# Two graph layers: most of each incidence tile is transposed by DMA instead of by TensorE

## The edit

Layer 1 is written anew, without loops. ScalarE now copies columns 0 to 1535 of an `inc` tile to `row_hi` in row layout, VectorE subtracts to `row_lo`, and one DMA transpose for each turns them into three quarters of `t_hi` and `t_lo`. The last 512 columns still take four transposes on TensorE, and one group on ScalarE and VectorE. `inc` is written over `adj` in a ring of five slots, and a slot is loaded again when the low parts of its tile are done. There are three `t_hi`/`t_lo` pairs, the product runs two tiles behind the transposes, and x1, v and y follow one tile later than before. At the start the weights are loaded after `x` and `adj` tile 2, and the first product waits for the DMA transposes of tile 0. Layer 2 computes the same; three v/y products and two small transposes now stand in its first scores.

```diff
...
-    RING = 4
+    ROW = N - BANK
+    LAST = NG - 1
+    RING = 5
+    TURNS = 3
     QK_SCALE = 1.0 / (2.0 * float(np.sqrt(D)))
...
         adj_s = sb("adj_s", [P, RING, N])
-        score = adj_s[:, RING - 2, :]
-        sign = sb("sign", [P, N], BF16)
-        mask = sb("mask", [P, N], BF16)
-        inc = [sb(f"inc{i}", [P, N]) for i in range(2)]
-        prob = [adj_s[:, RING - 1, :], inc[0][:, :]]
+        adj2_s = [adj_s[:, (NT + 0) % RING, :], adj_s[:, (NT + 1) % RING, :]]
+        score = adj_s[:, (NT + 2) % RING, :]
+        prob = [adj_s[:, (NT + 3) % RING, :], adj_s[:, (NT + 4) % RING, :]]
+        mask = [sb(f"mask{i}", [P, N], BF16) for i in range(2)]
+        row_hi = [sb(f"row_hi{i}", [P, N], F16) for i in range(2)]
+        row_lo = [sb(f"row_lo{i}", [P, N], F16) for i in range(2)]
         count = sb("count", [P, 2])
         head_r = sb("head_r", [P, 2])
-        t_hi = [sb(f"t_hi{i}", [P, NT, P], F16) for i in range(2)]
-        t_lo = [sb(f"t_lo{i}", [P, NT, P], F16) for i in range(2)]
-        deg = sb("deg", [P, 1])
+        t_hi = [sb(f"t_hi{i}", [P, NT, P], F16) for i in range(TURNS)]
+        t_lo = [sb(f"t_lo{i}", [P, NT, P], F16) for i in range(TURNS)]
+        deg = sb("deg", [P, NT])
         count_parts = sb("count_parts", [P, 2, 2])
-        deg_parts = sb("deg_parts", [P, 2, NG])
         deg_r = sb("deg_r", [P, NT])
...
+        turned_lo = [sem(f"turned_lo{i}") for i in range(2)]
         prod_done = sem("prod_done")
         deg_r_done = sem("deg_r_done")
         z_done = sem("z_done")
...
+            def load_adj1(n):
+
+                if n >= RING:
+                    sp.wait_ge(row_lo_done, n - RING + 1)
+                    sp.wait_ge(last_lo_done, n - RING + 1)
+                sp.dma_start(adj_s[:, n % RING, :], adj_rows[n, :, :]).then_inc(adj_loaded[n % RING], 16)
+
+            def load_adj2(t):
+
+                if t < 2:
+                    sp.wait_ge(row_lo_done, NT + t - RING + 1)
+                    sp.wait_ge(last_lo_done, NT + t - RING + 1)
+                else:
+                    sp.wait_ge(score_done, (t - 1) * NG)
+                sp.dma_start(adj2_s[t % 2], adj_rows[t, :, :]).then_inc(adj_loaded[(NT + t % 2) % RING], 16)
+
+            def turn_inc_hi(m):
+
+                if m >= TURNS:
+                    sp.wait_ge(prod_done, m - TURNS + 1)
+                sp.wait_ge(row_hi_done, m + 1)
+                sp.dma_start_transpose(t_hi[m % TURNS][:, 0:LAST * LANES, :],
+                                       row_hi[m % 2][:, 0:ROW]).then_inc(turned_hi[m % 2], 16)
+
+            def turn_inc_lo(m):
+
+                sp.wait_ge(row_lo_done, m + 1)
+                sp.dma_start_transpose(t_lo[m % TURNS][:, 0:LAST * LANES, :],
+                                       row_lo[m % 2][:, 0:ROW]).then_inc(turned_lo[m % 2], 16)
+
+            def turn_prob(t):
+
+                b = t % 2
+                sp.wait_ge(prod_done, NT + max(t - 1, 0))
+                sp.wait_ge(row_hi_done, NT + t + 1)
+                sp.dma_start_transpose(t_hi[b][:, :, :], row_hi[b][:, :]).then_inc(turned_hi[b], 16)
+                sp.wait_ge(row_lo_done, NT + t + 1)
+                sp.dma_start_transpose(t_lo[b][:, :, :], row_lo[b][:, :]).then_inc(turned_lo[b], 16)
+
...
+            load_adj1(2)
             sp.dma_start(bq_s[:, :], bq).then_inc(w_loaded, 16)
             for name, src in ((wq_s, wq), (wk_s, wk)):
                 sp.dma_start(name[:, :, :], src.rearrange("(k p) d -> p k d", p=P)).then_inc(w_loaded, 16)
             sp.dma_start(bk_s[:, :], bk).then_inc(w_loaded, 16)
-            load_x(0)
-            load_x(1)
-            load_halves(1)
-            load_x(2)
...
+            turn_inc_lo(0)
             sp.dma_start(wv_s[:, :, :], wv_t.rearrange("(k p) d -> p k d", p=P)).then_inc(wv_loaded, 16)
             sp.dma_start(bv_s[:, :], bv).then_inc(wv_loaded, 16)
-            sp.wait_ge(adj_loaded[1], 16)
-            load_adj1(3, 3)
-            with sp.Fori(RING, NT - RING + 1, RING) as n:
-                for slot in range(RING):
-                    load_adj1(n + slot, slot)
-            def turn_prob(t, b):
-
-                sp.wait_ge(prod_done, t + (NT - 1))
-                sp.wait_ge(p_hi_done, t + 1)
-                sp.dma_start_transpose(t_hi[b][:, :, :], p_hi[b][:, :]).then_inc(pt_hi_loaded[b], 16)
-                sp.wait_ge(p_lo_done, t + 1)
-                sp.dma_start_transpose(t_lo[b][:, :, :], p_lo[b][:, :]).then_inc(pt_lo_loaded[b], 16)
-
-            for b in range(2):
-                load_adj2(b, b, first=True)
+            load_adj1(4)
+            turn_inc_hi(1)
+            for s in range(1, NT):
+                turn_inc_lo(s)
+                if s - 1 + RING < NT:
+                    load_adj1(s - 1 + RING)
+                if s + 1 < NT:
+                    turn_inc_hi(s + 1)
             for t in range(2):
-                load_adj2(t + 2, t)
-                turn_prob(t, t)
-            for t in range(2, NT - 2):
-                load_adj2(t + 2, t % 2)
-                turn_prob(t, t % 2)
-                store_out(t - 2, t % 2)
-            for t in range(NT - 2, NT):
...
+            def product_group(p, t, g, right):
 
                 for j in range(g * LANES, (g + 1) * LANES):
-                    for a, (left, c) in enumerate(((t_hi[b], 0), (t_hi[b], D), (t_lo[b], 0))):
-                        last = nc.tensor.matmul(ps_o[b][:, 0:D], left[:, j, :], right[:, j, c:c + D],
+                    for a, (left, c) in enumerate(((t_hi[t], 0), (t_hi[t], D), (t_lo[t], 0))):
...
+            def inc_transposes(n):
+
+                pe.wait_ge(inc_done, n + 1)
+                if n >= 2:
+                    pe.wait_ge(last_lo_done, n - 1)
+                for i in range(LANES):
+                    c = ROW + i * P
+                    last = nc.tensor.transpose(ps_s[n % 2][:, i * P:(i + 1) * P], adj_s[:, n % RING, c:c + P],
+                                               ident[:, :])
+                last.then_inc(trans_done, 1)
+
...
-            def layer1_step(t, b, trans=((0,), (1,), (2,), (3,)), prod=True, vy=1, early_xt=True, late_xt=None):
-
...
+            def inc_product(m, g):
+
+                if g == 0:
+                    pe.wait_ge(turned_hi[m % 2], turned_count(m, m % 2))
+                    pe.wait_ge(turned_lo[m % 2], turned_count(m, m % 2))
+                    if m >= 2:
+                        pe.wait_ge(z_done, m - 1)
+                if g == LAST:
+                    pe.wait_ge(last_lo_done, m + 1)
+                product_group(m % 2, m % TURNS, g, x_split)
 
             pe.wait_ge(ident_ready, 1)
+            inc_transposes(0)
...
+            for s in range(2, NT + 2):
+                inc_product(s - 2, 0)
+                if s < NT:
+                    inc_transposes(s)
+                inc_product(s - 2, 1)
+                if s >= 4:
+                    x1_transpose(s - 4)
+                if s >= 5:
+                    v_y_product(s - 5)
+                inc_product(s - 2, 2)
+                inc_product(s - 2, 3)
...
                     qk_chunk(t, b, c)
                 prob_product(t - 2, b)
 
-
+            x1_transpose(NT - 2)
+            v_y_product(NT - 3)
+            qk_chunk(0, 0, 0, first=True)
+            qk_chunk(0, 0, 1, first=True)
+            x1_transpose(NT - 1)
             v_y_product(NT - 2)
-            pe.wait_ge(lo_done, NT * NG)
-            qk_chunk(0, 0, 0, first=True)
-            x1_transpose(NT - 1, 1)
-            for c in range(1, NG):
-                if c == NG - 1:
-                    pe.wait_ge(xt_lo_done, NT)
-                qk_chunk(0, 0, c, first=True)
+            qk_chunk(0, 0, 2, first=True)
+            pe.wait_ge(y_kept, (NT - 2) * KD)
+            pe.wait_ge(xt_lo_done, NT)
+            qk_chunk(0, 0, 3, first=True)
             v_y_product(NT - 1)
-
-            for c in range(NG):
-                qk_chunk(1, 1, c)
+            for t in range(1, 3):
+                for c in range(NG):
+                    qk_chunk(t, t % 2, c)
+            pe.wait_ge(v_lo_done, NT)
             pe.wait_ge(y_kept, NT * KD)
-            pe.wait_ge(v_lo_done, NT)
-            with pe.Fori(2, NT - 1, 2) as t:
+            prob_product(0, 0)
+            layer2_step(3, 1)
+            with pe.Fori(4, NT - 1, 2) as t:
                 for b in range(2):
                     layer2_step(t + b, b)
             for b in range(2):
...
-            def mask_tile(n, b):
-
-                act.wait_ge(inc_done, n)
+            def mask_tile(n):
+
+                b = n % 2
+                act.wait_ge(adj_loaded[n % RING], loaded_count(n))
+                act.wait_ge(inc_done, n - 1)
+                nc.scalar.activation(mask[b][:, :], adj_s[:, n % RING, :], ACT.Sign).then_inc(sign_done, 1)
                 act.wait_ge(sign_done, n - 1)
-                nc.scalar.activation(mask[:, :], sign[:, :], ACT.Relu,
+                act.wait_ge(count_done, n)
```

(234 more changed lines are left out.)

328 lines of the change are left out of this document (110 added, 218 removed).

## The computation

```python
def _layernorm(x, axis=-1, eps=1e-05):
    m = jnp.mean(x, axis=axis, keepdims=True)
    v = jnp.var(x, axis=axis, keepdims=True)
    return (x - m) / jnp.sqrt(v + eps)

# x: (2048, 256) f32, adj: (2048, 2048) f32, about 0.4% of it not zero, all >= 0
def _L0_gnn_ref(cur, incidence_m):
    head = (incidence_m > 0).astype(incidence_m.dtype)
    head = head / jnp.maximum(jnp.sqrt(jnp.sum(head * head, axis=-1, keepdims=True)), 1e-12)
    inc = incidence_m + head
    return (inc @ cur) / jnp.sum(inc, axis=-1, keepdims=True)

def _L1_gnn_ref(x, spatial, edge, Wq, bq, Wk, bk, Wv, bv):
    q = x @ Wq.T + bq
    k = x @ Wk.T + bk
    v = x @ Wv.T + bv
    a = q @ k.T * (1.0 / jnp.sqrt(q.shape[-1])) + spatial + edge
    return softmax(a, axis=-1) @ v

x = _layernorm(x + _L0_gnn_ref(x, adj))
return _layernorm(x + _L1_gnn_ref(x, adj, adj, Wq, bq, Wk, bk, Wv, bv))
```

## Where the time went without the edit

| What | Before |
|---|---|
| median of 3 runs | 339.28 us (337.61 to 339.47) |
| the profiled execution: time / span of its profile | 337.65 us / 335.8 us |
| busy over the span: PE, DVE, ACT, POOL | 93%, 73%, 54%, 15% |
| first and last product matmul of layer 1 that reads `t_hi` | start at 16.5 us and 156.6 us |
| first product matmul of layer 2 | 177.2 us |
| one group of 512 columns, PSUM to `t_hi` (ACT) / to `t_lo` (DVE) | 595 ns / 685 ns |
| `inc` from mask and `adj`, 128 x 2048 (DVE) | 2412 ns |
| DMA transpose of 128 x 2048 float16 (layer 2), issue to landing | median 3.7 us |

### Profiler output for the unedited kernel

The page is one execution under the profiler, slowest core; times in us unless marked ns, Lnnn a source line. Parts: engine busy times, 40 slices in busy tenths (PEclk is TensorE's granted clock), DMA queues, the critical chain, the costliest instruction groups (busy, mean ns, idle before and its releaser), DMA issues.

```text
span 335.8 us, 7247 instructions
## 1 busy us (share of the span) xinstructions
PE 313.1 (93%) x2524; PEld 242.6 (72%) x2524; DVE 245.5 (73%) x564; ACT 180.6 (54%) x258; POOL 50.1 (15%) x90
## 2 busy tenths in 40 slices
PE   0799998999999999999989999999999999999974
PEld 0588787999998988998537766677666776667763
DVE  3899898888888888956567777666876668766561
ACT  1656898888888888543344444442244432344400
POOL 1111225222222222212000000000000000000010
PEclk9999999999999999999999999999999999999998
DMA  6963334333333333300278999897769888693560
GB/s 205 385 271 126 127 125 147 125 121 132 113 122 122 125 125 125 126 0 0 67 192 198 276 232 251 227 245 185 224 193 245 218 209 209 192 245 86 141 143 31
DMA packets 77136, 55.65 MB, mean 166 GB/s; under 512 B 67776, under 2 KB 72768, under 8 KB 73280
## 3 DMA queue, kind: packets, MB, share of 16 engines
q1 hardware_dynamic: 77120, 55.45, 57.2%
HBM read 36.57 MB, written 2.10 MB: 115 GB/s over the span
## 4 chain that ended last, share of the span: by engine, by line
issue 52%; PE 33%; DVE 6%; DMA 3%; ACT 2%; SPq 1%; POOL 1%; POOLq 0%; DVEq 0%; ACTq 0%
PE ps_o L385 20%; PE ps_s L378 7%; DMA adj_s<-in_adj 3%; PE ps_t L412 3%; PE ps_t L419 2%; DVE inc L697 2%; DVE x_split L775 1%; ACT mask L547 1%; DVE t_lo L707 1%; DVE inc L793 1%; PE ps_t L397 1%; POOL rstd L310 1%; ACT t_hi L553 1%; ACT sign L541 1%; DVE mask L782 0%
## 5 line engine op out<-in xcount | busy, mean ns | idle before, releaser
L385 PE MATMUL ps_o<-v_split,t_hi 128*128 128x256 f16 x512 | 84.7, 273 | 2.1 <-DMA t_lo<-p_lo 2.0
L385 PE MATMUL ps_o<-x_split,t_hi 128*128 128x256 f16 x480 | 81.7, 273 | 0.2 <-DVE t_lo L707 0.2
L385 PE MATMUL ps_o<-v_split,t_lo 128*128 128x256 f16 x256 | 69.8, 273 | 0.0
L385 PE MATMUL ps_o<-x_split,t_lo 128*128 128x256 f16 x240 | 65.4, 273 | 0.0
L385 PEld LDWEIGHTS ps_o<-v_split,t_hi 128*128 128x128 f16 x512 | 50.0, 98 | 11.3 <-DVE z L715 2.3
L707 DVE TENSOR_TENSOR t_lo<-ps_s,t_hi 128x512 f16<-128x512 f32 x64 | 43.3, 685 | 16.5 <-ACT t_hi L553 16.5
L385 PEld LDWEIGHTS ps_o<-x_split,t_hi 128*128 128x128 f16 x480 | 46.3, 98 | 6.1 <-DVE t_lo L707 0.8
L310 POOL TENSOR_TENSOR rstd<-var_eps,minus_half 128x1 f32<-128x1 f32 x32 | 20.3, 634 | 198.2 <-DVE var_eps L722 198.2
L495 PE MATMUL ps_s<-xt_hi,yt_hi 128*128 128x512 f16 x128 | 48.5, 379 | 1.4 <-DVE chunk_max L889 1.4
L495 PE MATMUL ps_s<-xt_lo,yt_hi 128*128 128x512 f16 x128 | 48.5, 379 | 0.0
L495 PE MATMUL ps_s<-xt_hi,yt_lo 128*128 128x512 f16 x128 | 48.5, 379 | 0.0
(11 more groups left out here) (90 smaller groups left out, 431.9 us busy)
## 6 DMA issues: line engine op xcount, KB each, us to landing
adj_s<-in_adj SPq DMA_DIRECT2D x30, 1024.0 KB, 5.5
adj_s<-in_adj SPq DMA_DIRECT2D x4, 512.0 KB, 6.7
xs<-in_x SPq DMA_DIRECT2D x4, 512.0 KB, 8.1
out<-out_t SPq DMA_DIRECT2D x16, 128.0 KB, 2.4
wq_s<-in_wq SPq DMA_DIRECT2D x1, 256.0 KB, 5.6
wk_s<-in_wk SPq DMA_DIRECT2D x1, 256.0 KB, 5.6
wv_s<-in_wv_t SPq DMA_DIRECT2D x1, 256.0 KB, 9.8
t_hi<-p_hi SPq DMA_TRANSPOSE x16, 3.7
```

The source lines that it names most:

```text
L385: last = nc.tensor.matmul(ps_o[b][:, 0:D], left[:, j, :], right[:, j, c:c + D], start=(j == 0 and a == 0), stop=(j == NT - 1 and a == 2))
```

## Timing with the edit

Slower: a run takes 3.2% more time than it did.

| | Before | Changed |
|---|---|---|
| median | 338.44 us (337.48 to 339.47, 4 runs) | 349.15 us (348.22 to 349.73, 4 runs) |
| ratio | | 1.0319, 95% interval 1.0288 to 1.035 |
| profiled execution: time / span | 337.65 / 335.8 us | 349.22 / 347.4 us |
| first product matmul of layer 1 | 16.5 us | 27.0 us |
| last one of layer 1 | 156.6 us | 164.0 us |

The kernel became 3.2% slower; 328 us had been forecast. Layer 1 ends 7.4 us later, the seam between the layers is 1.7 us longer (22.3 against 20.6), and layer 2 is 2.5 us longer (155.8 against 153.3).

A forecast was written before the change was run, and what follows sets the result against it. TensorE was taken to bound both layers. A layer 1 tile falls from 8.7 to 7.7 us, 14 us over 14 tiles; with start and seam, 339 less 11 is 328 us, range 319 to 338 us.

The forecast's parts named there:

- What the change removes: Layer 1 tile: three of four inc transpose groups, 0.43 us each, leave TensorE, 1.3 us a tile, 8.7 to 7.4 us.
- chained waits will take part of the gain: Layer 1 tile: all engines end near 7.4 us, so waits make it 7.7 us; 14 us gained over 14 tiles.
- The rival named in the forecast, the DMA queue: Layer 1: DMA transposes and 1 MB loads in one queue need 8.7 us or more a tile, 343 us; slower 0.11.
- 6.9 us of DMA a tile: Layer 1 DMA: two transposes at three quarters, 3.8 us, with one adj load of about 3.0 us.
- The start gives nothing: Layer 1 start: first product at about 24 instead of 16.5 us, behind loads and two transposes; last ends near 145, not 157.
- At the seam 1 to 2 us more: Between the layers: the later v and y products cost 1 to 2 us more.
- layer 2 keeps its bound: Layer 2: TensorE stays the bound, busy 139.97 of 140 us before the change.

## Afterwards

### Why the prediction was wrong

**What the change removes was right.** The forecast took 1.3 us a tile off TensorE, three groups of four float32 transposes at 0.43 us, and said 7.4 us of work a tile would be left. With the low part of v moved ahead in VectorE's order, the kernel ran its tiles in 7.53 us with TensorE busy 19.90 of 20 us. The kernel before needed 8.64 us (its sixth and fifteenth product start at 63.7 and 141.5 us).

**The failed step: "chained waits will take part of the gain", 7.7 us a tile.** The forecast added the work of each engine and took the largest, 7.4 us, with 0.3 us for waits. The tile took 9.03 us, and this is the main cause of the slowdown. The queues of three engines formed a ring: TensorE's v product waited for the low part of v of the tile before; VectorE had that behind the last inc subtraction; that waited for ScalarE's high part of the same group; and ScalarE reached this only after 7.0 us of work that had itself begun by waiting for the v product. So ScalarE's 7.0 us without a gap and 2.0 us on VectorE and TensorE stood one behind the other. With the v low part ahead of the subtractions, and nothing else changed, the kernel took 337.37 us instead of 349.15, ratio to the kernel before 0.9957 (0.9928 to 0.9987), and layer 1's last product started 13.7 us earlier (150.3 instead of 164.0 us). The ring could have been seen in the code: in VectorE's old order the low part of v stands after the second of four group subtractions, in the new one behind all of the step's subtractions.

**The rival named in the forecast, the DMA queue, was not the cause.** For the slow side the forecast named transposes and 1 MB loads in one queue, 8.7 us or more a tile, and 343 us. That number lies nearer to the 349.15 us than the 328 does, but not by its mechanism. With seven eighths of the loads left out from tile 5 on, the DMA share fell from 0.82 to 0.57 and the tile still took 9.03 us; with the ring open the queue ran at 1.15 and did not hold TensorE. The forecast's 6.9 us of DMA a tile was itself too low: share times tile time gives 7.4 us (0.82 x 9.03) and, with seven eighths of the load left out, 5.1 us (0.57 x 9.03). By an estimate from these two, a load takes 2.6 us (3.0 forecast) and the two transposes 4.8 us (3.8 forecast). In the first tiles the queue does count: leaving out the loads from tile 5 on brought the ends of the fourth to sixth product 1.1 to 1.5 us forward.

**"The start gives nothing" was too kind.** The forecast let the first product begin at 24 us, behind the loads and two transposes, and counted on no further loss: the last one of layer 1 was to end near 145 us. The second transpose landed at 24.6 us (issued at 20.0, 4.7 us to landing), but the first product began at 27.0, after a wait of 2.1 us for the last low parts of x, which stand in VectorE's queue behind the low part of the first tile. With the ring open the last product of layer 1 ended at 150.7 us. The traces have these ends of products in layer 1:

| | fourth | last | the twelve tiles between |
|---|---|---|---|
| kernel before | 53.1 us | 157.0 us | 103.8 us |
| changed kernel | 62.1 us | 164.4 us | 102.3 us |
| changed, v low part moved ahead | 62.2 us | 150.7 us | 88.5 us |

The new start costs 9.0 us, with the ring or without. The twelve tiles behind it earn 15.3 us when the ring is open, and 1.5 us when it is closed. Two edits at the start, each on top of the open ring, brought no gain that can be told from noise: issuing the load ahead of the low transpose (ratio to the kernel before 0.9958) and doing the first row block one step earlier (0.9934, interval 0.991 to 0.9958), against 0.9957 with the open ring alone. In each the wait moved: to the low transpose of the second tile, 3.7 us, and to the row block ahead of the fourth product, 2.3 us. Which of loads, ScalarE's mask and VectorE's row blocks sets the start is not settled.

**"At the seam 1 to 2 us more" held, "layer 2 keeps its bound" only for its middle.** The seam grew by 1.7 us. Layer 2 took 155.8 instead of 153.3 us from its first to its last product. TensorE was full from 200 to 320 us; the loss is outside. The wait for the last low transpose was 3.0 us instead of 2.0, and the granted clock was 0.72 from 334 to 340 us. With the v low part moved ahead and the load issued ahead of the low transpose, no layer 2 matmul that reads v was longer than 273 ns in the profiled execution (421 ns in the changed kernel), and layer 2 took 154.1 us. So by estimate 1.7 of the 2.5 us go with the lower clock, and most of the rest is the 1.0 us of longer wait. Splitting the last probabilities ahead of a row block brought no gain that can be told from noise (0.9934, interval 0.9904 to 0.9965): VectorE's split waits for ScalarE and started at the same time.

**The account.** In the profiled executions, with the ring open the last product of layer 1 comes 6.3 us earlier than before, the seam takes 1.4 us and layer 2 2.5 us of it, and 2.4 us of span are left (over all executions the gain is 0.4%). The ring costs 13.7 us more and turns that into a loss. Set against the 21 us by which the forecast missed, about 14 are the ring (11.8 by the medians, 349.15 less 337.37), about 6 the start (150.7 instead of 145 us at the end of layer 1 with the ring open) and 2.5 layer 2. So even without the ring the forecast of 328 us would have been missed: that kernel took 337.37 us.

### What to carry to other kernels

When engines come out within a few tenths of each other, the sum of each is not the forecast: walk once round the queues of one step and look for a producer placed behind a wait for the very engine that needs it. In a trace the sign is a steady period with no engine full and the same gap on two engines; then follow the gap's releaser until you are back at the start. The Trainium skill, Perfetto Trace Analysis, section "Optimization Strategy" says that the same gap repeating can mean too few buffers; here it was the order of one queue, and no buffer was added to close it.

### What the runs showed of the hardware

GpSimd's reciprocal root of a 128 x 1 tile, 0.55 us in the kernel before, took 2.58 us in the changed one, when VectorE had just begun an operation with two large SBUF inputs. The timelines of both, the kernel before first; there VectorE was at an operation that reads PSUM:

```profile
102.48 0.69 DVE L707 TENSOR_TENSOR t_lo<-ps_s,t_hi 128x512 f16<-128x512 f32 x1
102.59 0.55 POOL L310 TENSOR_TENSOR rstd<-var_eps,minus_half 128x1 f32<-128x1 f32 x1 [1.99 <-DVE var_eps L722]
```

```profile
105.12 2.34 DVE L678 SCALAR_TENSOR_TENSOR adj_s<-mask,head_r,adj_s 128x2048 f32<-128x2048 bf16 x1
...
105.28 2.58 POOL L341 TENSOR_TENSOR rstd<-var_eps,minus_half 128x1 f32<-128x1 f32 x1 [2.42 <-DVE var_eps L715]
...
108.00 0.41 DVE L719 TENSOR_SCALAR x_t<-z,mv,rstd 128x256 f32<-128x256 f32 x1 [0.53 <-POOL rstd L341]
```

It ended at 107.86 us, 0.4 us after VectorE's operation (107.46), and VectorE then waited 0.53 us for it. In the kernel before none of its 32 took more than 0.83 us; in the changed one the longest took 2.59 us. The Trainium skill, SBUF — State Buffer, section "SBUF: two separate sides" says that a VectorE operation with two SBUF inputs and a GpSimd operation that reads SBUF take turns for a whole instruction. The trace agrees with that; no run tried another order of these two operations.

TensorE's clock stood at the lower of its two levels (1.2 and 2.4 GHz) after the engine had been idle. In the changed kernel it was busy for 0.70 us of the first stretch below and 4.90 us of the third, and then waited 2.08 us for the first product. The granted clock fell during that wait, stood at 0.50, the lower level, from 27 to 32 us, and was back at 1.00 from 33 us on. In between TensorE worked without a gap. The columns are the length, busy us and instructions of TensorE, its weight loads, VectorE, ScalarE and GpSimd, then granted clock, DMA share and GB/s.

```profile
12.00:18.00 6.00, 0.70 (x4) 0.30 (x2) 5.50 (x7) 4.48 (x5) 2.53 (x2) 1.00 1.07 375
18.00:20.00 2.00, 1.54 (x5) 1.14 (x6) 1.90 (x4) 1.97 (x2) 0.37 (x1) 1.00 1.08 403
20.00:25.00 5.00, 4.90 (x28) 4.28 (x27) 1.35 (x2) 5.00 (x5) 1.81 (x4) 1.00 1.12 260
25.00:27.00 2.00, 0.03 (x1) 0.06 (x2) 2.00 (x3) 1.97 (x2) 0.32 (x1) 0.61 0.79 247
27.00:32.00 5.00, 5.00 (x24) 3.73 (x25) 4.96 (x10) 4.00 (x7) 4.52 (x3) 0.50 1.02 231
32.00:33.00 1.00, 1.00 (x10) 0.82 (x8) 1.00 (x3) 0.97 (x2) 0.00 (x0) 0.86 0.85 164
33.00:40.00 7.00, 7.00 (x66) 6.32 (x65) 5.76 (x6) 5.46 (x6) 2.95 (x3) 1.00 1.29 248
```

Three matmuls of the first product, two that read `t_hi` and one that reads `t_lo` (not shown), took 0.64 us from start to start, and 0.34 us some 5 us later:

```profile
27.57 0.63 PE L412 MATMUL ps_o<-x_split,t_hi 128*128 128x256 f16 x2
...
28.21 0.63 PE L412 MATMUL ps_o<-x_split,t_hi 128*128 128x256 f16 x2
...
32.26 0.40 PE L412 MATMUL ps_o<-x_split,t_hi 128*128 128x256 f16 x2
...
32.60 0.38 PE L412 MATMUL ps_o<-x_split,t_hi 128*128 128x256 f16 x2
```

The run with the v low part moved ahead has the same slow pace there (a pair of these matmuls at 27.62 us took 0.64 us), while its records of the granted clock say 1.00 from 26 to 30 us. So in that stretch the pace of the matmuls tells the level, and the records of that run do not.
